# Both of a layer's last images through the forward transforms side by side

## The edit

At a layer's end, image 63's forward-h writes into the banks of the pixels and of u (0, 4, 1, 5), which are idle then, its turn goes into u's buffer (`u_sb`), and its spectrum into a free part of bank 1. Since it shares no place with image 62, two waits fall away for it: on the copy of image 62's spectrum, and on image 62's forward-w. The order in the three instruction streams changes too: TensorE does both forward-h and then both forward-w, and VectorE turns image 63's pixels ahead of image 62's turn between the transforms.

```diff
--- before.py
+++ after.py
@@ -137,6 +137,7 @@
         ps = ctx.enter_context(nc.psum_tensor("ps", [128, 8, 512], f32))
         x_ps, g_ps, u_ps, t_ps = ps[:, 0:2], ps[:, 2:4], ps[:, 4:6], ps[:, 6:8]
         y_ps = [ps[:, n, 0:256] for n in (2, 6, 3, 7)]
+        y_end, s_end = [ps[:, n, 0:256] for n in (0, 4, 1, 5)], ps[:, 1, 256:256 + SPEC]
         s_ps, h_ps = ps[:, 2, 256:256 + SPEC], ps[:, 7, :]
         yx_ps, sx_ps = [ps[:, 2, 0:Q * 96], ps[:, 0, 0:Q * 96]], [ps[0:3 * MODES, n, 0:Q * 40] for n in (3, 1)]
         x_f, g_f, t_f = (v.rearrange("p a b -> p (a b)") for v in (x_ps, g_ps, t_ps))
@@ -400,26 +401,27 @@
                                       start=False, stop=True, skip_group_check=True)
                 last.then_inc(pe_x, 1)
 
-            def forward_h(v, u):
+            def forward_h(v, u, y_to=y_ps):
 
                 after(pe, dve_x, v + 1)
-                after(pe, act_s, v)
+                if y_to is y_ps:
+                    after(pe, act_s, v)
                 pe.sem_inc(passed, 1)
                 for hh in range(2):
                     for q in range(4):
                         for y in range(2):
                             src = x_turned[u][q * 32:(q + 1) * 32, y * 512 + hh * 256:y * 512 + (hh + 1) * 256]
-                            last = mm(y_ps[q][y * 64:(y + 1) * 64, :], fwd_h[hh][q * 32:(q + 1) * 32, :],
+                            last = mm(y_to[q][y * 64:(y + 1) * 64, :], fwd_h[hh][q * 32:(q + 1) * 32, :],
                                       src,
                                       start=hh == 0, stop=hh == 1, skip_group_check=True)
                 last.then_inc(pe_y, 1)
 
-            def forward_w(v, parity):
+            def forward_w(v, parity, s_to=s_ps, y_from=y_sb):
 
                 after(pe, dve_y, v + 1)
                 for k in range(KHH):
                     for j in range(4):
-                        last = mm(s_ps[j * 32:(j + 1) * 32, k * 40:(k + 1) * 40], y_sb[:, k * 128 + j * 32:k * 128 + (j + 1) * 32],
+                        last = mm(s_to[j * 32:(j + 1) * 32, k * 40:(k + 1) * 40], y_from[:, k * 128 + j * 32:k * 128 + (j + 1) * 32],
                                   fwd_w[parity], start=True, stop=True, skip_group_check=True)
                 last.then_inc(pe_s, 1)
 
@@ -476,9 +478,9 @@
 
                 if layer < LAST:
                     image_loop(pe, layer_pass, UNROLL[layer])
+                    forward_h(v0 + GI - 1, 1, y_end)
                     forward_w(v0 + GI - 2, parity)
-                    forward_h(v0 + GI - 1, 1)
-                    forward_w(v0 + GI - 1, parity)
+                    forward_w(v0 + GI - 1, parity, s_end, u_sb)
                 else:
                     image_loop(pe, last_pass, UNROLL[layer])
                     fc1(GI - 1, 0, 1)
@@ -515,10 +517,10 @@
                 after(act, pe_x, v + 1)
                 act.activation(b_buf[u][:, :], x_f, ACT.Gelu).then_inc(act_b, 1)
 
-            def keep_spec(v, i):
+            def keep_spec(v, i, s_from=s_ps):
                 after(act, pe_s, v + 1)
                 act.sem_inc(passed, 1)
-                act.activation(spec[:, :, :, ds(i, 1)].rearrange("p a b c -> p (a b c)"), s_ps, ACT.Copy).then_inc(act_s, 1)
+                act.activation(spec[:, :, :, ds(i, 1)].rearrange("p a b c -> p (a b c)"), s_from, ACT.Copy).then_inc(act_s, 1)
 
             for layer in range(LAYERS):
                 v0 = layer * GI
@@ -558,7 +560,7 @@
                 if layer < LAST:
                     image_loop(act, layer_pass, UNROLL[layer])
                     keep_spec(v0 + GI - 2, GI - 2)
-                    keep_spec(v0 + GI - 1, GI - 1)
+                    keep_spec(v0 + GI - 1, GI - 1, s_end)
                 else:
                     image_loop(act, last_pass, UNROLL[layer])
                     head(GI - 1, 0, 1)
@@ -628,13 +630,14 @@
                                          b_buf[u][:, half].rearrange("p (t k c b) -> p t k c b", t=8, k=2, c=16))
                 last.then_inc(dve_x, 1)
 
-            def turn_y(v):
+            def turn_y(v, y_to=y_sb, banks=2):
 
                 after(dve, pe_y, v + 1)
-                after(dve, pe_s, v)
+                if y_to is y_sb:
+                    after(dve, pe_s, v)
                 for n in range(2):
-                    last = dve.transpose(y_sb[:, :].rearrange("p (k c q) -> p c k q", c=C, q=4)[:, n * 16:(n + 1) * 16],
-                                         ps[:, 2 + 4 * n:4 + 4 * n, 0:256].rearrange("p x (c q) -> p c x q", c=16))
+                    last = dve.transpose(y_to[:, :].rearrange("p (k c q) -> p c k q", c=C, q=4)[:, n * 16:(n + 1) * 16],
+                                         ps[:, banks + 4 * n:banks + 2 + 4 * n, 0:256].rearrange("p x (c q) -> p c x q", c=16))
                 last.then_inc(dve_y, 1)
 
             def keep_h(m):
@@ -665,9 +668,9 @@
 
                 if layer < LAST:
                     image_loop(dve, layer_pass, UNROLL[layer])
+                    turn_x(v0 + GI - 1, 1)
                     turn_y(v0 + GI - 2)
-                    turn_x(v0 + GI - 1, 1)
-                    turn_y(v0 + GI - 1)
+                    turn_y(v0 + GI - 1, u_sb, 0)
                 else:
                     image_loop(dve, last_pass, UNROLL[layer])
                     keep_h(GI - 2)
```

## What the kernel has to compute

```python
def _spectral_conv(x, w):                       # M1 = M2 = 20
    x_ft = jnp.fft.rfft2(x, norm='ortho')
    out = jnp.einsum('bixy,ioxy->boxy', x_ft[:, :, :M1, :M2], w.astype(x_ft.dtype))
    ...
    return jnp.fft.irfft2(out_ft, s=(H, W), norm='ortho')
...
for sw, cw, cb in ((sw0, cw0, cb0), (sw1, cw1, cb1), (sw2, cw2, cb2), (sw3, cw3, cb3)):
    x1 = _spectral_conv(x, sw)
    x2 = jnp.einsum('bchw,oc->bohw', x, cw) + cb[None, :, None, None]
    x = _gelu(x1 + x2)
```

## The kernel as it stood

| what | value |
|---|---|
| median of 3 runs | 1926.69 us (1921.88 to 1929.46) |
| profiled execution | 1920.78 us, span 1919.0 us |
| TensorE matmul busy | 1686.9 us (88%) |
| VectorE busy | 1113.2 us (58%) |
| ScalarE busy | 699.2 us (36%) |
| start of image 62's forward-h, of image 63's, of the next mixing, end of layer 0 | 410.78, 415.43, 420.55 us |
| the same, end of layer 1 | 765.87, 770.47, 775.59 us |
| the same, end of layer 2 | 1120.61, 1125.52, 1130.66 us |

### Its profile

One profiled execution on the slowest core, in us unless ns is written; L12 is line 12 of the kernel. 1 busy time (PEld: TensorE's weight loads), 2 busy tenths in 40 slices (PEclk: granted clock), 3 DMA queues, 4 the chain that ended last, 5 costly groups with the idle time before them and its releaser, 6 DMA issues. The chain is left out here.

```text
span 1919.0 us, 99350 instructions
## 1 busy us (share of the span) xinstructions
PE 1686.9 (88%) x44176; PEld 991.9 (52%) x44176; DVE 1113.2 (58%) x1907; ACT 699.2 (36%) x903; POOL 91.1 (5%) x76
## 2 busy tenths in 40 slices
PE   8889999988999999889999989999999477777777
PEld 6766666665555555645555564343333243535353
DVE  5367777754777777367777753333333346464645
ACT  2223333322333333223333324555555234343434
POOL 0000000000000000000000000000000104040404
PEclk9899999988999999899999989999999768585959
DMA  7045555423777777167777723333333200000000
GB/s 234 22 134 169 170 167 165 160 100 128 259 261 263 258 259 249 51 234 258 266 257 260 253 103 110 121 121 121 121 121 121 63 1 12 0 11 0 5 0 5
DMA packets 123764, 269.26 MB, mean 140 GB/s; under 512 B 21149, under 2 KB 71902, under 8 KB 123550
## 3 DMA queue, kind: packets, MB, share of 16 engines
q1 hardware_dynamic: 93358, 159.84, 24.5%
q10 hardware_dynamic: 30320, 108.17, 16.4%
HBM read 138.99 MB, written 102.76 MB: 126 GB/s over the span
## 5 line engine op out<-in xcount | busy, mean ns | idle before, releaser
L516 ACT ACTIVATE b_buf<-ps 128x1024 f32<-128x1024 f32 x256 | 261.9, 1023 | 588.1 <-PE ps L398 588.1
L636 DVE STREAM_TRANSPOSE y_sb<-ps 128x512 f32<-128x512 f32 x384 | 252.3, 696 | 258.5 <-PE ps L412 258.5
L619 DVE STREAM_TRANSPOSE u_sb<-ps 128x1024 f32<-128x1024 f32 x256 | 312.7, 1222 | 152.8 <-PE ps L361 152.8
L398 PEld LDWEIGHTS ps<-consts,u_sb 64*64 64x64 f32 x16384 | 272.6, 136 | 126.1 <-issue 126.1
L398 PE MATMUL ps<-consts,u_sb 64*64 64x64 f32 x16384 | 298.5, 222 | 12.8 <-issue 7.0
L627 DVE STREAM_TRANSPOSE x_turned_g<-b_buf 128x512 f32<-128x512 f32 x384 | 242.6, 671 | 0.0
L361 PE MATMUL ps<-tt,consts 64*64 64x256 f32 (+1 forms) x2048 | 220.1, 448 | 23.1 <-DMA tt<-mixed 11.7
L387 PE MATMUL ps<-x_in,conv_sb 64*64 64x512 f32 x1536 | 210.3, 615 | 20.5 <-DMA x_in<-x_pixels 15.5
L412 PE MATMUL ps<-x_turned_g,consts 32*64 32x256 f32 x6144 | 222.6, 393 | 6.4 <-ACT spec L521 3.8
L412 PEld LDWEIGHTS ps<-x_turned_g,consts 32*64 32x64 f32 x6144 | 116.3, 133 | 130.7 <-issue 111.7
L422 PEld LDWEIGHTS ps<-consts,y_sb 128*32 128x32 f32 x7680 | 90.7, 113 | 127.2 <-DVE y_sb L636 110.3
(11 more groups left out here) (142 smaller groups left out, 1340.8 us busy)
## 6 DMA issues: line engine op xcount, KB each, us to landing
x_pixels<-b_buf ACTq DMA_DIRECT2D x192, 512.0 KB, 5.8
x_in<-x_pixels SPq DMA_DIRECT2D x192, 512.0 KB, 8.2
mixw<-in_mix_w SPq DMA_DIRECT2D x150, 128.0 KB, 8.3
tt<-mixed SPq DMA_DIRECT2D x256, 60.0 KB
tt<-mixed SPq DMA_DIRECT2D x256, 40.0 KB
mixw<-in_mix_w ACTq DMA_DIRECT2D x10, 640.0 KB, 4.0
x_in<-in_x_cols SPq DMA_DIRECT2D x64, 64.0 KB, 3.6
x_a<-in_x_rows SPq DMA_DIRECT2D x16, 192.0 KB, 3.8
```

Source lines behind the costliest of these rows:

```text
L398: last = mm(x_ps[x * 64:(x + 1) * 64, y, t * 64:(t + 1) * 64], u_sb[y * 64:(y + 1) * 64, t * 128 + x * 64:t * 128 + (x + 1) * 64], inv_h[y ...
L516: act.activation(b_buf[u][:, :], x_f, ACT.Gelu).then_inc(act_b, 1)
L619: dve.transpose(u_sb[:, :].rearrange("p (x o b) -> p o x b", o=C, b=2), u_ps.rearrange("p k (n o q) -> p o (k n) q", o=C, q=4)).then_inc(d ...
L636: last = dve.transpose(y_sb[:, :].rearrange("p (k c q) -> p c k q", c=C, q=4)[:, n * 16:(n + 1) * 16], ps[:, 2 + 4 * n:4 + 4 * n, 0:256].r ...
```

## Forecast, written ahead of the run

Where the change acts, a chain of waits and no engine's throughput was taken as the bound. The chain's 9 to 10.5 us and 1 us from the clock made about 11 us of 1926.69: 1915.5 us, range 1908 to 1921.5.

## Timing with the edit

The edit saved 0.54% of the run time.

The kernel after the change takes 1915.14 us (median of 7 runs, 1908.95 to 1917.41) against 1928.08 us before (7 runs, 1921.55 to 1930.54). The ratio is 0.9946, with a 95% interval of 0.9926 to 0.9966; that is 10.4 us less (1928.08 x 0.0054), with 6.6 to 14.3 us inside the interval. The two medians lie 12.9 us apart, which is inside it too.

The account below looks back on a forecast made before the run.

Parts of the forecast that it names:

- the chain: Ends of three layers: overlapping the last two images' forward transforms starts the next mixing earlier, 9 to 10.5 us in all.
- the 0.5% that was held the likelier: Whole kernel: chance 0.57 for faster by over 0.5%, 0.41 for within 0.5%, 0.02 for slower.
- a chain of waits: Layer's tail: waits run TensorE, VectorE, TensorE, ScalarE, twice over, and the next mixing can't start before their end.
- image 63's pixels can be turned in VectorE's idle time: Layer 1's end: Gelu ends at 765.30, VectorE is free, so the 1.26 us turn is ready by about 767.0.
- the copy's wait held back image 63's forward-h: Layer 1's end: the last forward-h starts only at 770.47 because it waits for the copy of image 62's spectrum.
- The size of the chain's gain: Each layer end: mixing starts 3.5 us earlier, of which 0.4 to 0.6 us may be lost to forward-h.
- The clock's extra: Layer ends: fewer gaps let TensorE's clock fall later or not at all, up to 2 or 3 us each; 1 us counted.
- The rival: Layer ends: clock still falls, slowing the mixing; half the gain returned, some 5 us left, 1921.5 us; within 0.5% had 0.41.

## Looking back

### Why the prediction came out, and the one term that missed

The forecast was 1915.5 us with a range of 1908 to 1921.5, and 1915.14 us was measured (ratio 0.9946, 0.9926 to 0.9966, 10.4 us less). The main cause is that at the end of three layers the last two images' forward transforms now overlap instead of following each other: from the start of image 62's turn between the transforms to the next mixing it took 8.14, 7.82 and 7.85 us before and 4.73, 4.23 and 4.34 us after, 10.5 us less in sum. This part is called the tail here. At the end of layer 0 the granted clock was 0.50 throughout the tail in both kernels, and it fell by 3.41 us, so there the overlap alone shortened it; at the ends of layers 1 and 2, where the clock in the tail rose as well (0.62 to 1.00 and 0.62 to 0.84), it fell by hardly more, 3.59 and 3.51 us. No work was removed.

That forecast and time agree within 0.4 us is luck. The changed kernel's own runs reach from 1908.95 to 1917.41 us, and the parts of the forecast 11 us erred in opposite directions: by the profiled executions the chain gave 10.5 us where about 10 were counted, and the clock and the pauses took 0.9 us where 1 us was counted as a gain. The gain of 0.54% has an interval of 0.34 to 0.74%, so it isn't resolved whether it is over the 0.5% that was held the likelier.

- **That the layer's end is a chain of waits and not limited by any engine's throughput.** Right: with nothing less to do, the chain shortened. From image 63's Gelu to the mixing there were 184 matmuls, 9 VectorE and 5 ScalarE instructions at the ends of layers 0 and 1, before and after.
- **That image 63's pixels can be turned in VectorE's idle time.** Right: at the end of layer 1, with both pixel turns in a row (2.45 us), VectorE was through at 763.19 and still waited 0.65 us for image 62's forward-h, which ended at about 763.8. With VectorE's new order as the only change the kernel took 1923.2 us, ratio 0.9989 (0.9966 to 1.0011): no gain can be measured for the early turn while the forward-h waits for image 62's copy.
- **That the copy's wait held back image 63's forward-h.** Right as to which wait ended last, but the pixel turn ended only 0.41, 0.11 and 0.11 us ahead of the copy at the three ends: with places of its own for image 63 and the old orders, the forward-h waited for the pixel turn instead, and the kernel took 1924.0 us, ratio 0.9996. With the places and the early pixel turn, but TensorE doing the forward-w of 62 first, it was 1919.9 us, ratio 0.9972 (0.9948 to 0.9995), and VectorE stood idle 3.00 us between the two turns at the end of layer 1. Of the kernels that were run, only the one with its own places, the early pixel turn and the early forward-h lets one turn follow the other at once, at the end of layer 1 (0.39 and 0.32 us of idle time at the ends of layers 0 and 2). Places and early forward-h without the early pixel turn were not run.
- **The size of the chain's gain, 3.5 us per end less 0.4 to 0.6 us where forward-h is slow, 9 to 10.5 us.** Right: the tails gave 3.4, 3.6 and 3.5 us. At the ends of layers 0 and 2 image 63's forward-h ran at the low clock, VectorE waited 0.39 and 0.32 us for it, and image 63's turn started 1.71 and 1.64 us after image 62's instead of 1.24 us at the end of layer 1; that is the loss of 0.4 to 0.6 us, measured as 0.47 and 0.40. At the end of layer 2 it was nearly made good by something that the sum didn't have: the last forward-w ran at the full clock (0.59 us, before 0.89), so at least 0.3 us of the 10.5 are the clock's. At the full clock, where the forecast still allowed a loss of 0.4 us, nothing was lost: both forward-h together took 2.40 us. The buffer for the second turn is a small part: with one buffer for both, every tail was 4.77 us, and the kernel took 1916.3 us, ratio 0.9949 (0.9924 to 0.9975).
- **The clock's extra, counted as 1 us.** This is the term that missed, for it had one part only. The mixings did come out 1.1 us shorter in sum (72.50 to 71.39 us, granted clock 0.91 before and 0.96, 0.93 and 0.93 after). In four other variants of the kernel they took 70.0 to 73.3 us, one profile each, so that the change brought the 1.1 us is likely and not shown. But ahead of the tails, from image 63's Gelu to image 62's turn, the profiled execution lost 2.0 us (12.4 to 14.4 us in sum): at the ends of layers 0 and 2 TensorE paused for 2.14 us instead of 1.59 and for 0.67 instead of 0.39 with no releaser in the profile, and ran the forward-h that followed at the low clock. The term counted what the clock gives back in one direction only and put the stretch ahead of the tails at no change. Those same parts took 12.8 to 13.8 us in those four variants; one of them, with one buffer for both turns, has the same code there and took 13.2 us. So at least 1.2 of the 2.0 us vary from execution to execution, and the trace doesn't show that the change brought the rest; that stays open.
- **The rival, that the low clock would stay as long and slow the mixing, giving back half of the gain.** It didn't happen. At the end of layer 1 the granted clock was 1.00 for the whole 7.45 us up to the mixing, after 0.74 over 11.32 us, and fell only in the mixing, which still took 23.83 us instead of 24.21. The low stretch got shorter with the idle time. Windows that lie wholly in it show a granted clock of 0.50, so a mean of 0.74 over 11.32 us stands for 0.26 x 11.32 x 2 us at the low level; an estimate by this for layer 1's end, with the mixing, is 0.26 x 11.32 x 2 + 0.09 x 24.21 x 2 = 10.2 us before and 0.07 x 23.83 x 2 = 3.3 us after. At the ends of layers 0 and 2 the same working gives 13.6 and 10.2 us before and 10.2 and 6.7 us after.

The Trainium skill, "TensorE: Matmul & The Clock Gate", section "What's actually happening", says that the matmul array starts from a half-rate clock of 1.2 GHz and is let up to 2.4 GHz by its own activity. By that rule, the trace agrees: both levels show in the same instructions (32 matmuls of forward-h in 1.12 or 2.01 us, a forward-w in 0.58 or 0.90 us; granted clock 1.00 over the changed kernel's tail at layer 1's end and 0.50 over the one at layer 0's), and the low one follows the idle stretches at a layer's end.

The Trainium skill, "PSUM — Partial Sum Buffer", section "PSUM bank collisions raise a hardware error", says that two engines must not be in one bank and quadrant at the same time. The kernel keeps to that: while VectorE reads image 62's banks 2, 3, 6 and 7, TensorE writes image 63's in 0, 1, 4 and 5. No run here shows what would happen otherwise.

### What to carry to other kernels

At a pipeline's end look for chains of two items that follow each other only because they share a place, and for buffers that the drained stages have left free: 7.9 us per end became 4.4 us with no new memory. Check what ends just before the wait that you take away (here the pixel turn, 0.1 to 0.4 us ahead of it), and change the order in the engines' streams with it; places alone and VectorE's order alone gave nothing that could be measured. For gains of this size read the stretch in the trace, because a span moved by up to 7 us in a part where the code was the same.

### What was not expected

- TensorE pauses in the middle of a run of ready matmuls at the end of layer 0, always after the same 35th of 40 forward-w matmuls: 1.59 us before, 2.14, 2.14, 2.41, 2.14 and 2.41 us in the other five kernels. The profile gives no releaser ("issue"), and the pause is as long as half of a tail. First before, then after:

```profile
409.77 0.27 PE L422 MATMUL ps<-consts,y_sb 128*32 128x40 f32 x5 [1.59 <-issue]
```

```profile
410.36 0.35 PE L424 MATMUL ps<-consts,y_sb 128*32 128x40 f32 x5 [2.14 <-issue]
```

  The traces point to the loading of code. In all six, one 16 KB packet of the DMA queue that the profile calls "instruction" (q8) starts shortly before or in the pause, and TensorE goes on 2.2 to 2.4 us after the packet's start: before from 407.55 to 409.77, after from 407.95 to 410.36, in the others 2.25 to 2.35 us. The shorter pauses in the first forward-h of the layer's end fit it too: at the end of layer 2 the packet starts at 1119.29 before and at 1117.63 after, and TensorE goes on at 1121.66 and 1119.89. This is a coincidence in time that repeats; no run moved the code, so the cause isn't shown.
- With VectorE's order alone changed, the tails were 0.65 us longer in sum in its one profile (24.46 against 23.81). No new wait shows there; image 62's forward-w took 0.90 and 0.89 us instead of 0.58 at two of the ends, at the low clock.
